# A four-layer model's first stage: kernel 2 normalized in place, column sums in another bank, tokens scaled earlier, and a table loaded in pieces

### What does this kernel compute?

```python
h = concatenate([emb_table[ids], stft_feat @ proj_w.T + proj_b])   # opening
y = layernorm(h)
Q, K, V = (split_heads(y @ W.T + b) for W, b in ...)               # 16 heads of 16
Q_lm, K_lm = means over segments of Q, K                           # 128 landmarks
kernel_2 = softmax(einsum('bhmd,bhnd->bhmn', Q_lm, K_lm))
# _iterative_inv(kernel_2) starts from kernel_2.T / max(sum(kernel_2, axis=-2)),
# one maximum over all batches and heads, so all of kernel_2 is needed first
```

### What was edited?

Kernel 2 is no longer written to a buffer of its own: the exponentials rotate through three buffers and are normalized in place. GpSimd normalizes one step later, at the head of its step. TensorE makes the column sums in bank 3, where the values were, after the values and after the transposes of the next tokens, and these transposes stand ahead of the logits. VectorE takes the statistics and scales the tokens before it adds the values' bias. In the opening the table is loaded as 32 rows, 8 rows and one row cut in 16; ScalarE takes every other embedding copy, the scaling of wq and bq, and two casts, and GpSimd's memsets move there.

```diff
-                    sp.dma_start(tok_l[V:TOKR, :], t["interp"]).then_inc(in_tok, 16)
+                    for first, last in ((0, 32), (32, PAIRS)):
+                        sp.dma_start(tok_l[V + first:V + last, :], t["interp"][first:last, :]).then_inc(in_tok, 16)
+                    sp.dma_start(tok_l[TOKR - 1:TOKR, :].rearrange("o (b l) -> o b l", l=L),
+                                 t["interp"][PAIRS:PAIRS + 1, :].rearrange("o (b l) -> o b l", l=L)).then_inc(in_tok, 16)
...
+                    act.wait_ge(in_q, 16 * 2)
+                    act.activation(wq[0][:], wq[0][:], ACT.Copy, scale=0.0625)
+                    act.activation(bq[0][:], bq[0][:], ACT.Copy, scale=0.0625)
+                    act.wait_ge(in_const, 16 * 3)
+                    act.activation(mask[:], mask32[:], ACT.Copy)
+                    act.activation(identb[:], ident[:], ACT.Copy)
+                    for n in range(1, NTILE // 4, 2):
+                        act.wait_ge(tok_ps, n + 1)
+                        act.activation(h[:, 4 * n:4 * n + 4, :].rearrange("p (a c) d -> p a (c d)", a=2),
+                                       bank(2 * (n % 2), 2), ACT.Copy).then_inc(tok_act, 1)
...
-                    for n in range(4):
+                    for n in (0, 2):
                         embedded(n)
...
-                return eng.tensor_tensor(k2[:, first:end], expo[c % 2][:, first:end],
+                return eng.tensor_tensor(expo[c % EXPS][:, first:end], expo[c % EXPS][:, first:end],
...
+            def normalized(b):
+                return [c for c in ((b - 2,) if b < NB - 3 else (b - 2, b - 1) if b == NB - 3 else (b - 1,)) if has(c)]
...
+                        for c in normalized(b):
+                            sp.wait_ge(k2_pool, (c + 1) * CHUNK)
+                            sp.wait_ge(k2_dve, c + 1)
+                            sp.dma_start(k2_dram[c], expo[c % EXPS][:].rearrange("p h m -> p (h m)"))\
+                              .then_inc(k2_stored[c % EXPS], 16)
                         if has(b + 2):
...
                     for b in STEPS:
+                        for c in normalized(b):
+                            pool.wait_ge(col_ps, c + 1)
+                            for n in range(CHUNK):
+                                normalize(pool, c, n * J, (n + 1) * J).then_inc(k2_pool, 1)
+                        if has(b + 5):
+                            ln_rstd(pool, b + 5, ln_stat, pow_step, ln_rstd_done)
                         if has(b + 3):
                             landmarks(b + 3)
...
-                            if has(b - 2):
-                                act.wait_ge(k2_pool, (b - 1) * CHUNK)
-                                act.wait_ge(k2_dve, b - 1)
-                                act.wait_ge(col_ps, b - 1)
+                            if has(b - EXPS):
+                                act.wait_ge(k2_stored[b % EXPS], 16 * (b // EXPS))
...
-                    dve.tensor_scalar(wq[0][:], wq[0][:], 0.0625, None, ALU.mult).then_inc(start_done, 1)
-                    dve.tensor_scalar(bq[0][:], bq[0][:], 0.0625, None, ALU.mult).then_inc(start_done, 1)
...
                         maxima(b, 1)
+                        if has(b + 5):
+                            ln_statistics(dve, b + 5, b + 5, ln_step, ln_stat)
...
                         if has(b + 5):
-                            ln_statistics(dve, b + 5, b + 5, ln_step, ln_stat)
+                            if has(b + 4):
+                                dve.wait_ge(yT_ps, b + 5)
+                            ln_scale(dve, b + 5, b + 5, ln_rstd_done, y_done)
                         if has(b + 4):
...
-                            dve.tensor_reduce(cmax[:, b - 1:b], bank(0), axis=AX.X, op=ALU.max).then_inc(col_done, 1)
-                            if has(b - 2):
-                                dve.wait_ge(k2_stored, (b - 1) * 16)
+                            dve.tensor_reduce(cmax[:, b - 1:b], bank(3), axis=AX.X, op=ALU.max).then_inc(col_done, 1)
                             normalize(dve, b - 1, HALF, H).then_inc(k2_dve, 1)
-                        if has(b + 5):
-                            if has(b + 4):
-                                dve.wait_ge(yT_ps, b + 5)
-                            ln_scale(dve, b + 5, b + 5, ln_rstd_done, y_done)
...
-                        if has(b - 1):
-
-                            pe.wait_ge(rinv_done, b)
-                            for i in range(H):
-                                last = pe.matmul(bank(0)[...], rinv[...], expo[(b - 1) % 2][:, i, :], start=True, stop=True)
-                            last.then_inc(col_ps, 1)
                         if has(c):
                             if has(c - 1):
                                 pe.wait_ge(v_done, c * NT)
+                            if has(b - 2):
+                                pe.wait_ge(col_done, b - 1)
                             project_tokens(pe, 3, wv[0]).then_inc(v_ps, 1)
+                        if has(b + 5):
+                            pe.wait_ge(y_done, (b + 6) * NT)
+                            if has(c):
+                                pe.wait_ge(yT_done, c + 1)
+                            transpose_y(pe, yT_ps)
+                        if has(b - 1):
+
+                            pe.wait_ge(rinv_done, b)
+                            pe.wait_ge(v_done, min(c + 1, NB) * NT)
+                            if has(b - 2):
+                                pe.wait_ge(col_done, b - 1)
+                            for i in range(H):
+                                last = pe.matmul(bank(3)[...], rinv[...], expo[(b - 1) % EXPS][:, i, :], start=True, stop=True)
+                            last.then_inc(col_ps, 1)
                         logits(b + 1, 0)
                         logits(b + 1, 1)
-                        if has(b + 5):
-                            pe.wait_ge(y_done, (b + 6) * NT)
-                            if has(b - 1):
-                                pe.wait_ge(col_done, b)
-                            transpose_y(pe, yT_ps)
```

More of the change, by code:

```diff
@@ L122, in build @@
         opening = ExitStack()
-        k2 = sb("k2", [P, H, M], F32, opening)
+        expo_outer = [sb(f"expo{x}", [P, H, M], F32, opening) for x in (0, 2)]
         cs = sb("cs", [P, 3, NK, D], F32, opening)
@@ L170, in build @@
             hs = sb("hs", [P, 3], F32, tmp)
-            neg = sb("neg", [P, NK, D], F32, tmp)
-            in_fr, in_wp, in_ids, in_tok, in_ffn, in_const, in_rest, zero_done = (sem(s) for s in (
-                "in_fr", "in_wp", "in_ids", "in_tok", "in_ffn", "in_const", "in_rest", "zero_done"))
+            neg = expo_outer[1][:, 0:NK * D // M, :].rearrange("p (k x) m -> p k (x m)", k=NK)
+            in_fr, in_wp, in_ids, in_tok, in_ffn, in_const, in_q, in_rest, zero_done, ones_done = (sem(s) for s in (
+                "in_fr", "in_wp", "in_ids", "in_tok", "in_ffn", "in_const", "in_q", "in_rest", "zero_done", "ones_done"))
             hot_fr_ready, hotT_ready, dft_ready = sem("hot_fr_ready"), sem("hotT_ready"), sem("dft_ready")
@@ L177, in build @@
                 "spec_ready", "sq_ready", "m2_ready", "mag_ready"))
-            root_ready, proj_ps, proj_ready, tok_ps, tok_done = (sem(s) for s in (
-                "root_ready", "proj_ps", "proj_ready", "tok_ps", "tok_done"))
+            root_ready, proj_ps, proj_ready, tok_ps, tok_done, tok_act = (sem(s) for s in (
+                "root_ready", "proj_ps", "proj_ready", "tok_ps", "tok_done", "tok_act"))
             habs_ready, hsum_ready, ffn_step = sem("habs_ready"), sem("hsum_ready"), sem("ffn_step")
@@ L209, in _ @@
                         for dst, name in ((wq, "wq"), (wk, "wk"), (wv, "wv"), (bq, "bq"), (bk, "bk")):
-                            sp.dma_start(dst[n][:], t[f"{name}{n}"]).then_inc(in_rest, 16)
+                            scaled = n == 0 and name in ("wq", "bq")
+                            sp.dma_start(dst[n][:], t[f"{name}{n}"]).then_inc(in_q if scaled else in_rest, 16)
                         sp.dma_start(bv[n][:], t[f"bv{n}"].partition_broadcast(P)).then_inc(in_rest, 16)
                     sp.dma_start(bf[:], t["bf"].partition_broadcast(P)).then_inc(in_rest, 16)
-                    sp.wait_ge(in_rest, 16 * (6 * 2 + 1))
+                    sp.wait_ge(in_rest, 16 * (6 * 2 + 1 - 2))
                 @block.gpsimd
                 def _(pool):
+                    for n, stack in enumerate((kstk, klstk)):
+                        pool.memset(stack[STACK:P], 1.0).then_inc(ones_done, 1)
+                        pool.wait_ge(ones_done, n + 1)
                     pool.wait_ge(habs_ready, 1)
@@ L281, in _ @@
                                       apply_absolute_value=True).then_inc(habs_ready, 1)
-                    for n in range(4, NTILE // 4):
+                    for n in range(4, NTILE // 4, 2):
                         embedded(n)
@@ L293, in _ @@
                     dve.wait_ge(ffn_step, s.next())
```

(96 more changed lines are left out.)

### What did one profiled run look like?

One profiled execution on the slowest core, in us unless ns is written; L12 is line 12 of the kernel. 1 busy time (PEld: TensorE's weight loads), 2 busy tenths in 40 slices (PEclk: granted clock), 3 DMA queues, 4 the chain that ended last, 5 costly groups with the idle time before them and its releaser, 6 DMA issues. The chain is left out here.

```text
span 1904.4 us, 41550 instructions
## 1 busy us (share of the span) xinstructions
PE 1646.8 (86%) x15606; PEld 1460.1 (77%) x15606; DVE 1268.8 (67%) x3691; ACT 1083.7 (57%) x2719; POOL 511.7 (27%) x1048
## 2 busy tenths in 40 slices
PE   3667774699999999999999999999957889988976
PEld 3555553599999999989998999999945677777764
DVE  2557776477667766776677667767655778777863
ACT  1157675376667566756666676667622444544443
POOL 0347674122223222222222222222211111111110
PEclk7888786599999999999999999999977999999997
DMA  4076687512330233033203321330013433443340
GB/s 138 20 224 199 191 214 221 156 34 60 90 91 21 72 90 91 9 85 90 70 24 90 91 52 41 90 74 3 1 34 101 139 122 115 130 146 117 120 130 18
DMA packets 100519, 180.96 MB, mean 95 GB/s; under 512 B 16085, under 2 KB 78805, under 8 KB 92469
## 3 DMA queue, kind: packets, MB, share of 16 engines
q1 hardware_dynamic: 99886, 176.73, 33.3%
q10 hardware_dynamic: 432, 1.57, 0.3%
HBM read 111.01 MB, written 78.25 MB: 99 GB/s over the span
## 5 line engine op out<-in xcount | busy, mean ns | idle before, releaser
L942 POOL TENSOR_TENSOR ya<-ey,e 128x32 f32<-128x32 f32 x768 | 283.8, 381 | 759.3 <-ACT e L978 754.4
L1198 PE MATMUL ps<-ey 128*128 128x144 f32 x3072 | 414.8, 288 | 3.0 <-DVE ey L1072 2.7
L1198 PEld LDWEIGHTS ps<-ey 128*128 128x128 f32 x3072 | 387.4, 190 | 13.5 <-DVE ey L1072 13.0
L978 ACT ACTIVATE e<-ps 128x288 f32<-128x288 f32 x768 | 296.4, 419 | 146.1 <-PE ps L1198 112.5
L1222 PE MATMUL ps<-gu,e 128*128 128x144 f32 x2560 | 346.6, 289 | 0.4 <-DVE gu L1060 0.4
L1222 PEld LDWEIGHTS ps<-gu,e 128*128 128x128 f32 x2560 | 322.7, 190 | 10.0 <-issue 9.3
L991 ACT ACTIVATE ey<-ps 128x288 f32<-128x288 f32 x640 | 248.0, 410 | 99.0 <-PE ps L1222 69.0
L1060 DVE SCALAR_TENSOR_TENSOR gu<-ey,e 128x256 f32<-128x256 f32 x640 | 270.8, 423 | 0.0
L1072 DVE SCALAR_TENSOR_TENSOR ey<-ey,ya 128x32 f32<-128x32 f32 x640 | 115.6, 190 | 188.9 <-ACT ey L991 171.7
L1057 DVE SCALAR_TENSOR_TENSOR gu<-e,ey 128x32 f32<-128x32 f32 x768 | 159.1, 212 | 80.7 <-ACT e L978 76.5
L1509 PE MATMUL ps<-mask,identb 128*128 128x256 bf16 x512 | 144.0, 281 | 43.9 <-DVE nmax L1414 16.3
(11 more groups left out here) (181 smaller groups left out, 3023.4 us busy)
## 6 DMA issues: line engine op xcount, KB each, us to landing
k_scratch<-k SPq DMA_DIRECT2D x16, 1024.0 KB, 5.5
k2n<-k_scratch SPq DMA_DIRECT2D x16, 1024.0 KB, 11.7
qstk<-tok_parts SPq DMA_DIRECT2D x16, 768.0 KB, 5.6
kstk<-tok_parts SPq DMA_DIRECT2D x16, 768.0 KB, 8.4
tok_parts<-partsb SPq DMA_DIRECT2D x32, 384.0 KB, 2.6
tok_parts<-partsb SPq DMA_DIRECT2D x32, 256.0 KB, 2.9
tok_parts<-tok_parts SPq DMA_DIRECT2D x28, 256.0 KB, 7.1
tok_parts<-partsa SPq DMA_DIRECT2D x18, 384.0 KB, 2.7
```

The lines of the kernel that those rows point to most:

```text
L942: pool.tensor_tensor(ya[:, a], ey[:, a, :, P:EW], e2[:, a, :, P:EW], ALU.add).then_inc(ya_done, 1)
L978: act.activation(e2[:, a], prod(a)[:, :, 0:EW], ACT.Copy).then_inc(sq_act, 1)
L1198: last = pe.matmul(prod(a)[:, i, 0:EW], ey[:, a, i, 0:P], ey[:, a, i, :], start=True, stop=True)
```

### How fast was the old version?

| what | value |
|---|---|
| time, median of three | 1900.97 us (1898.65 to 1902.52) |
| the profiled execution's own time | 1906.21 us |
| its span | 1904.4 us |
| busy: PE, DVE, ACT, POOL | 1646.8, 1268.8, 1083.7, 511.7 us |
| last embedding copy ends, first LayerNorm of stage one starts | 64.7, 73.50 us |
| column maxima (L694) of batches 0, 10 and 15 start | 152.9, 293.17, 349.91 us |
| granted clock 235 to 255 us, 315 to 355 us | 0.91, 0.50 |
| DMA 235 to 255 us, and 295 to 315 us | 232, 264 GB/s (busy share 0.90, 0.90) |

### What did the forecast say?

The prediction took the kernel as one chain of stages, where savings in the first two move everything behind forward: 22 us in the opening plus 22 us in the first stage, together 44 us, gave 1857 us, range 1842 to 1880.

### Did it help?

New time over old: 0.9822, so faster.

The changed kernel takes 1866.29 us (four runs, 1863.47 to 1871.21) where the kernel before takes 1899.81 us in the same set: a ratio of 0.9822, 95% interval 0.9806 to 0.9837. That is 33.5 us or 1.8 per cent less. The forecast was 1857 us with 1842 to 1880 as its range.

The account below looks back on a forecast made before the run.

Parts of the forecast that it names:

- the opening: Start of the kernel up to the first stage: table in pieces, scalings and casts on ScalarE, together 22 us saved.
- the first stage: Second stage touched: scaled tokens and transposes come ahead; ten steps 15 us, early steps 4, last steps 3, sum 22 us.
- what held the opening: Before the embedding: TensorE idles 22.48 us because the 656 KB table of 41 rows goes through very few DMA engines.
- 17 for the table: Opening: loaded in pieces, the table should land near 28 to 30 us, worth about 17 us.
- The scalings and casts: Opening: scalings of wq and bq, moved from VectorE to ScalarE beside the embedding, save 4.6 us, with two casts 5.
- 12.5 us a step for 14.0: First stage, steady steps: part of the 3.4 us from addition to transposes is gained, 15 us over ten steps.
- strongest case for the other side: Table lands as late as before and later column sums delay VectorE and ScalarE 2 us in sixteen steps: 1928 us; slower 0.02.
- 3 us in the last steps: End of the first stage: waits for the stored kernel 2, 2.95 and 0.56 us, go, giving 3 us.
- The term of the early steps: First stage, the five steps before the ten steady ones: 4 us saved.

### Why was the prediction right in its range and wrong in one half?

The main cause of the 33.5 us is the table of the opening loaded by rows that divide well. With nothing but the pieces added to the kernel before, it took 1877.2 us for 1901.1: 23.9 us. With every change but the pieces it took 1895.9 us for 1901.1. The rest of the opening gave 3.7 us more, and the new order of the first stage, from which half of the gain was expected, 5 to 7 us.

**Right: what held the opening.** The prediction said that TensorE's 22.5 us of idle time were one transfer of 41 rows over very few DMA engines. From 24.5 to 37.5 us of the trace before, the DMA share is 0.06, one engine of 16, at 26 GB/s (windows view: stretch, length, busy us of PE, PEld, DVE, ACT and POOL, granted clock, DMA share, GB/s):

```profile
24.50:37.50 13.00, 0.00 (x0) 0.00 (x0) 0.00 (x0) 0.00 (x0) 0.00 (x0) 0.65 0.06 26
```

Two transfers of all 41 rows and half the columns left the time as it was (1901.9 us against 1900.4), two transfers of 32 and 9 rows took 1873.4 us. The Trainium skill, page "DMA: Bandwidth & Descriptors", section "Why a DMA increments its semaphore by 16 and not by 1", says that a transfer goes over the largest number of engines, up to 16, that divides its slowest dimension, and so over one for 127 partitions. The runs agree: 41 is prime, and with two transfers of all 41 rows the rate of one engine stayed. At 26 GB/s 656 KB last 25 us, but the table took longer than that: it was issued at 2.92 us, and its last row ended at 45.2 us (the last packet of 16 KB in the trace before), since its engine carried shares of the other loads as well: from 25 to 39 us packets of 4 and 6 KB of ScalarE's queue stand between the rows of the table.

**Sized too small: the opening.** The forecast was 22 us, 17 for the table and 5 for scalings and casts. With all opening edits and the old first stage the kernel took 1873.5 us, 27.5 us less, and the first LayerNorm started 31.4 us earlier in the trace. The table gave more than 17 us for two reasons. The embedding started 22.0 us earlier, at 24.60 us, because the table no longer came last (what the embedding waited for was VectorE's copy of the projection, done at 24.5 us), whereas I had assumed that it would land at 28 to 30 us. And it ran 2.7 us shorter, 14.08 us for 16.82: after 22.5 idle us the granted clock was 0.50, the level of 1.2 GHz, for the first 3.8 us, while in the changed kernel TensorE came from the projection, which had ended 0.43 us before, and was granted 1.00. The two windows, before and after:

```profile
46.60:50.40 3.80, 3.80 (x9) 3.08 (x10) 0.01 (x1) 0.00 (x0) 0.00 (x0) 0.50 0.71 235
```

```profile
24.60:28.00 3.40, 3.40 (x16) 3.01 (x17) 1.22 (x1) 1.44 (x4) 0.00 (x0) 1.00 0.98 334
```

The scalings and casts were put at 5 us; the traces show 6.1 us with the other small edits of the opening, the medians 3.7 us, which is not clear of the spread between runs.

**Wrong: the first stage, 22 us forecast, 5 to 7 us measured.** The medians of the kernel with the new opening alone and of the changed one differ by 7.3 us, their traces by 5.0 us up to the last column maxima. The step that failed is "12.5 us a step for 14.0". The prediction had read the wait for values and the late scaling of tokens as the loop that sets the step, took 3.4 us off it, and left part of that for TensorE, ScalarE and transfers. The waits did go: VectorE's wait for values fell from 36.6 us in ten steps to none. But the ten steps took 136.1 us, and with the old order and the new opening 136.2 us; the 140.3 us of the kernel before are the upper end of what the old order took in five traces. TensorE's wait for scaled tokens, which was to go, was 38.9 us in ten steps for 23.7. What was missed is that the order on VectorE is itself the loop. The column sums now come behind the transposes, so VectorE waits 19.7 us for them in ten steps, and behind that wait it has 0.69 us of column maxima, 1.38 us of normalizing, 2.05 us of a split and the maxima of the next logits, for which ScalarE then stands 40.1 us for 10.5 before. The prediction named this delay in its strongest case for the other side, 2 us in each of sixteen steps, and didn't put it into its sum. It is shown by moving the split alone ahead of that wait: the wait for column sums fell to 2.0 us and ScalarE's to 14.4 us in ten steps, the step fell to 12.3 us, and the kernel to 1854.4 us, 11.9 us below the changed one, with the same instructions on every engine. The split also took 1.51 us there for 2.06, so of the 1.3 us a step up to 0.5 us can be its shorter time and not the filled wait; no run parts the two. Transfers were not the limit, for they ran at 243 GB/s in that kernel and at 215 in the changed one.

**Also wrong, a small term: 3 us in the last steps.** The waits for the store of kernel 2, 2.95 and 0.56 us on VectorE, are gone, but the five steps take 56.7 us before and after, and 57.2 us with the new opening alone. What took the place of these waits was not looked into. The term of the early steps, 4 us, came out at 4.5 us against the kernel with the new opening alone; which part of the new order gives it is not shown.

The two errors have opposite signs, 5.5 us too little in the opening and about 15 too much in the first stage, so the sum of 44 us for a measured 33.5 stayed in the range. That the total came near is luck: neither half was close to its 22 us, and the surplus of one covered part of what the other lacked. (27.5 and 7.3 us add up to 34.8 and not 33.5, since the kernel before took 1901.1 us beside one kernel and 1899.8 us beside the other.)

### What carries over to other kernels?

Look at the DMA rate in the opening: a long stretch at the rate of one engine (here 26 GB/s, a share of 0.06) while an engine idles points to a transfer whose row count has no useful divisor; cut it by rows, as cutting by columns changed nothing here (1901.9 us for 1900.4). When a wait is removed in a software pipeline, follow the in-order program of each engine once around before sizing the gain: the same wait may come back one instruction later, and what stands behind it decides. A piece of work that is ready early belongs ahead of the wait.

### What did the runs show of the hardware that was not expected?

GpSimd and VectorE lengthen each other. GpSimd's two halves of the normalizing took 1.09 us each before and 1.82 us on average in the ten steps of the kernel after, where they run beside VectorE's normalizing and split; that split took 1.31 us before and 2.06 us after. Elsewhere in the step it went the other way: VectorE's split before it took 1.80 us on average before, with part of GpSimd's landmarks beside it, and 1.21 us after. With the one split moved ahead of the wait, GpSimd's halves took 1.41 us and the split 1.51 us. The Trainium skill, page "SBUF — State Buffer", section "SBUF: two separate sides", says of the port pair that both use that it is locked for a whole instruction and that the other one blocks. The lengths fit it: the two halves from 217.74 us took 4.00 us together, 1.8 us more than twice 1.09, beside a normalizing of 1.38 us and a split of 2.05 us on VectorE. The clearest case stands in the trace before, where VectorE scales two numbers per partition:

```profile
71.47 1.97 POOL L597 MEMSET klstk<- 32x2048 bf16 x1
```

The scaling of bq beside it ran from 71.61 to 73.46 us and ended with the memset, at 73.44 us; on ScalarE the same took 0.19 us. So the 4.6 us of the two scalings before seem to be in part the price of the memsets next to them; no run moved the memsets alone.

One load on one engine held up the others. With the table undivided, the queue of loads stood for 19.9 us at one issue (18.59 to 38.52 us in the trace before), where no issue took over 5.1 us in the changed kernel. A load of another queue, 768 KB, landed 25.0 us after its issue, and 23.7 us after it in the changed kernel with the table whole; with the table in pieces it landed after 9.9 us with no other change, and after 10.4 us in the changed kernel (issues of the DMA view, before and after):

```profile
cs<-in_cs ACTq DMA_DIRECT2D x1, 768.0 KB, 25.0
```

```profile
cs<-in_cs ACTq DMA_DIRECT2D x1, 768.0 KB, 10.4
```

The last stage, untouched in all of these kernels, took between 383.8 and 391.9 us in the traces. A gain of a few microseconds upstream is therefore read from the rows of its own stage.
